# Cross attention: the value product with 32-column weights in four column groups, and the work between the groups in other places

### What does this kernel compute?

```python
q = q.reshape(b, -1, H, DK).transpose(0, 2, 1, 3)      # 16 heads, DK = 16
scores = jnp.einsum('bhqd,bhkd->bhqk', q, k) / jnp.sqrt(jnp.float32(DK))
attn = jax.nn.softmax(scores, axis=-1)                 # over the 77 rows of the context
x = jnp.einsum('bhqk,bhkd->bhqd', attn, v)
x = x.transpose(0, 2, 1, 3).reshape(b, -1, H * DK)
return jnp.matmul(x, Wo) + bo
```

### What does the change do?

The weights of the value product are now 32 columns: 16 of v and 16 of ones (the row sum comes out 16 times). The turned probabilities of both halves, 256 columns, are streamed through them. The four heads of a group use the four 32-column groups of the array (`tile_position=(0, j * WIDTH)`), so one group of heads fills the 128 partitions of one PSUM bank, transposed. ScalarE copies that bank out (`copy_mixed`, four per item), and TensorE turns it back, eight transposes of 128 x 128 per item (`turn_mixed`), after which VectorE divides as before. The steps are now ordered by group of heads and then by half. Keys and values are projected in two stages of their own, and the stages between the steps have new places on every engine, those of the two heads too. The declarations of semaphores, banks and some waits renamed after them are left out below.

```diff
@@ -1120,19 +1120,19 @@
-        def head(t, p):
-            dve.wait_ge(self.s_got[p], landed(t, p) * (H * 2))
-            wait(dve, self.s_x, t)
-            for i, s in enumerate((self.s_first, self.s_sum)):
-                for h in range(H):
-                    share = self.share[:, bass.ds((t * H + h) * 2 + i, 1)]
-                    last = nc.vector.scalar_tensor_tensor(self.sum[:, h, :], self.got[:, p, h * 2 + i, :], share,
-                                                          tile_of(self.k.x, t, h) if i == 0 else self.sum[:, h, :],
-                                                          ALU.mult, ALU.add)
-                last.then_inc(s, 1)
-                if i == 0:
-                    dve.wait_ge(s, t + 1)
+        def add(t, p, i):
+            if i == 0:
+                dve.wait_ge(self.s_got[p], landed(t, p) * (H * 2))
+                wait(dve, self.s_x, t)
+            else:
+                dve.wait_ge(self.s_first, t + 1)
+            for h in range(H):
+                share = self.share[:, bass.ds((t * H + h) * 2 + i, 1)]
+                last = nc.vector.scalar_tensor_tensor(self.sum[:, h, :], self.got[:, p, h * 2 + i, :], share,
+                                                      tile_of(self.k.x, t, h) if i == 0 else self.sum[:, h, :],
+                                                      ALU.mult, ALU.add)
+            last.then_inc(self.s_sum if i else self.s_first, 1)
@@ -1144,7 +1144,7 @@
-        return {0: [(0, place)], 3: [(1, head)], 4: [(1, statistics)], 5: [(1, finish)]}
+        return {0: [(0, place), (1, at(add, 0))], 1: [(1, at(add, 1))], 3: [(1, statistics)], 5: [(1, finish)]}
...
@@ -1202,11 +1202,12 @@
         k_diag = ph.sb("k_diag", [P, 2, C, P // DH, SC])
-        v_sb = ph.sb("v", [P, 2, HEADS, DV])
+        v_sb = ph.sb("v", [P, 2, HEADS, WIDTH])
         shifted = ph.sb("shifted", [P, 2, GROUP, SC])
         probs = ph.sb("probs", [P, 2, GROUP, SC])
         top = ph.sb("top", [P, 2, GROUP])
-        p_t = ph.sb("p_t", [P, 2, GROUP, P])
+        p_t = ph.sb("p_t", [P, 2, GROUP, S])
+        mixed = ph.sb("mixed", [P, 2, GROUPS, S])
...
@@ -1317,11 +1323,12 @@
                 first, last_ones = head.gpsimd(pool) if head is not None else ([(0, take_x)], [])
-                pipeline(pool, B, [(F, diagonal)] + first + ([(O, residual)] if biased else []) + [(O, norm)] + last_ones)
+                pipeline(pool, B, last_ones + [(F, diagonal)] + first + ([(O, residual)] if biased else []) + [(O + 1, norm)])
             @block.tensor
             def _(pe):
                 pe.wait_ge(s_w, n_w)
+                pe.wait_ge(s_set, 1)
@@ -1336,18 +1343,22 @@
-                def project_kv(t, p):
+                def project_k(t, p):
                     pe.wait_ge(s_ctx[p], landed(t, p))
                     pe.wait_ge(s_xt, t + 1)
                     for m in range(C):
                         for c in range(C):
-                            nc.tensor.matmul(ps_a[:, m * SC:(m + 1) * SC], wk[:, c, m * P:(m + 1) * P],
-                                             ctx[:, p, c, :], start=(c == 0), stop=(c == C - 1))
+                            last = nc.tensor.matmul(ps_a[:, m * SC:(m + 1) * SC], wk[:, c, m * P:(m + 1) * P],
+                                                    ctx[:, p, c, :], start=(c == 0), stop=(c == C - 1))
+                    last.then_inc(s_k_ps, 1)
+                def project_v(t, p):
+                    pe.wait_ge(s_kt, t + 1)
                     for c in range(C):
                         last = nc.tensor.matmul(ps_a[0:SC, D:2 * D], ctx[:, p, c, :], wv[:, c, :],
                                                 start=(c == 0), stop=(c == C - 1))
-                    last.then_inc(s_kv_ps, 1)
+                    last.then_inc(s_v_ps, 1)
...
@@ -1378,18 +1389,22 @@
-                def values(t, p, g):
-                    h, gg = g // GROUPS, g % GROUPS
-                    pe.wait_ge(s_pt, t * N + g + 1)
-                    if g == 0:
+                def values(t, p, gg):
+                    pe.wait_ge(s_pt, t * N + H * gg + H)
+                    if gg == 0:
                         pe.wait_ge(s_v, t + 1)
-                    if gg == 0:
-                        wait(pe, s_o, t * H + h - 1)
+                    wait(pe, s_mixed, t * GROUPS + gg)
                     for j in range(GROUP):
-                        n = gg * GROUP + j
-                        last = nc.tensor.matmul(ps_o[h][:, n * DV:(n + 1) * DV], p_t[0:SC, g % 2, j, :],
-                                                v_sb[0:SC, p, n, :], start=True, stop=True)
+                        last = nc.tensor.matmul(ps_v[j * WIDTH:(j + 1) * WIDTH, 0:S], v_sb[0:SC, p, gg * GROUP + j, :],
+                                                p_t[0:SC, gg % 2, j, :], start=True, stop=True, tile_position=(0, j * WIDTH))
+                    last.then_inc(s_mixed_ps, 1)
+                def turn_mixed(t, p, h):
+                    if h == 0:
+                        pe.wait_ge(s_mixed, t * GROUPS + GROUPS)
+                    wait(pe, s_o, t * H + h)
+                    for gg in range(GROUPS):
+                        last = nc.tensor.transpose(ps_o[:, gg * P:(gg + 1) * P], mixed[:, p, gg, h * P:(h + 1) * P], k.identity[:, :])
@@ -1413,12 +1428,14 @@
-                between = {0: [(F, turn_x)], 1: [(F, project_kv)], 2: [(F, project_q)], 3: [(O, turn_o)], 5: [(O, project_o)]}
+                between = {0: [(F, turn_x)], 1: [(F, project_k)], 2: [(O, at(turn_mixed, 0))], 3: [(F, project_q)],
+                           4: [(O, at(turn_mixed, 1))], 5: [(F, project_v)], 6: [(O, turn_o)], 7: [(O, project_o)]}
                 stages = []
                 for g in range(N):
                     stages += [(M, at(turn_probs, g)),
-                               (M if g + 2 < N else F, at(scores, (g + 2) % N)),
-                               (M if g >= 1 else O, at(values, (g - 1) % N))]
+                               (M if g + 2 < N else F, at(scores, (g + 2) % N))]
+                    if g % H == 0:
+                        stages.append((M if g else O, at(values, (g // H - 1) % GROUPS)))
...
@@ -1459,35 +1476,42 @@
                     act.wait_ge(s_pt_ps, t * N + g + 1)
-                    wait(act, s_o_ps, t * N + g - 1)
-                    nc.scalar.copy(p_t[0:SC, g % 2, :, :].rearrange("p n q -> p (n q)"),
-                                   ps_p[g % 2][0:SC, :]).then_inc(s_pt, 1)
+                    gg, h = g // H, g % H
+                    wait(act, s_mixed_ps, t * GROUPS + gg - 1)
+                    nc.scalar.copy(p_t[0:SC, gg % 2, :, h * P:(h + 1) * P],
+                                   ps_p[g % 2][0:SC, :].rearrange("p (n q) -> p n q", n=GROUP)).then_inc(s_pt, 1)
+                def copy_mixed(t, p, gg):
+                    act.wait_ge(s_mixed_ps, t * GROUPS + gg + 1)
+                    if gg == 0:
+                        wait(act, s_o_ps, (t - 1) * H)
+                    nc.scalar.copy(mixed[:, p, gg, :], ps_v[:, 0:S]).then_inc(s_mixed, 1)
                 def copy_ot(t, p):
                     act.wait_ge(s_ot_ps, t + 1)
                     wait(act, s_out, t)
                     nc.scalar.copy(o_t[:, :, :].rearrange("p c n -> p (c n)"), ps_b[:, :]).then_inc(s_ot, 1)
-                between = {0: [(F, copy_xt)], 1: [(F, copy_k)], 2: [(F, copy_q)], 3: [(O, copy_ot)]}
+                between = {0: [(F, copy_xt)], 1: [(F, copy_k)], 3: [(F, copy_q)], 6: [(O, copy_ot)]}
                 stages = []
                 for g in range(N):
                     stages += [(M if g + 1 < N else F, at(exponent, (g + 1) % N)), (M, at(copy_pt, g))]
+                    if g % H == 1:
+                        stages.append((M if g > 1 else O, at(copy_mixed, (g // H - 1) % GROUPS)))
                     stages += between.get(g, [])
                 pipeline(act, B, stages)
             @block.vector
             def _(dve):
-                for i in range(2):
-                    last = nc.vector.memset(v_sb[:, i, :, DH:DV], 1.0)
-                last.then_inc(s_ones, 1)
+                nc.vector.memset(v_sb[:, :, :, DH:WIDTH].rearrange("p a n d -> p (a n) d"), 1.0).then_inc(s_set, 1)
                 if fc is not None:
                     dve.wait_ge(s_w, n_w)
                     nc.vector.tensor_tensor(wq[:, :, :], wq[:, :, :], fc[:, :, :], ALU.mult).then_inc(s_wfc, 1)
                 def copy_v(t, p):
-                    dve.wait_ge(s_kt, t + 1)
-                    wait(dve, s_o_ps, (t - 1) * N)
+                    dve.wait_ge(s_v_ps, t + 1)
+                    wait(dve, s_mixed_ps, (t - 1) * GROUPS)
@@ -1506,7 +1530,7 @@
                             shifted[:, g % 2, :, :], src,
-                            msk[:, p, g // GROUPS, :].unsqueeze(1).to_broadcast([P, GROUP, SC]), ALU.add).then_inc(s_masked, 1)
+                            msk[:, p, g % H, :].unsqueeze(1).to_broadcast([P, GROUP, SC]), ALU.add).then_inc(s_masked, 1)
@@ -1517,10 +1541,10 @@
```

(26 more changed lines are left out.)

### What does the profiler show before the change?

The page is one execution under the profiler, slowest core; times in us unless marked ns, Lnnn a source line. Parts: engine busy times, 40 slices in busy tenths (PEclk is TensorE's granted clock), DMA queues, the critical chain, the costliest instruction groups (busy, mean ns, idle before and its releaser), DMA issues. The chain is left out here.

```text
span 3961.3 us, 70732 instructions
## 1 busy us (share of the span) xinstructions
PE 3130.6 (79%) x20792; PEld 2712.9 (68%) x20793; DVE 2764.4 (70%) x6299; ACT 1705.0 (43%) x3483; POOL 1524.5 (38%) x1786
## 2 busy tenths in 40 slices
PE   0023555999999942999799889999799999958887
PEld 0011223999898841888699878888699999946665
DVE  2747774777776356444388778888588888859997
ACT  4542673444444311444333222222244444438887
POOL 0503663444444200343266556677322212212222
PEclk9998676999999755999899999999899999979999
DMA  3201111111222112233321200000100000000000
GB/s 128 88 5 49 47 48 53 30 31 30 25 30 30 47 44 69 92 99 101 85 59 58 66 9 16 19 16 16 41 21 20 21 20 21 15 22 17 22 21 27
DMA packets 141132, 164.07 MB, mean 41 GB/s; under 512 B 41456, under 2 KB 124016, under 8 KB 140784
## 3 DMA queue, kind: packets, MB, share of 16 engines
q1 hardware_dynamic: 119920, 105.23, 8.5%
q0 software_dynamic: 21120, 57.70, 6.1%
HBM read 113.60 MB, written 49.28 MB: 41 GB/s over the span
## 5 line engine op out<-in xcount | busy, mean ns | idle before, releaser
L1391 PEld LDWEIGHTS xattn_ps_o<-xattn_v,xattn_p_t 77*128 77x128 f32 x4096 | 540.5, 192 | 70.8 <-issue 1.6
L1391 PE MATMUL xattn_ps_o<-xattn_v,xattn_p_t 77*128 77x17 f32 x4096 | 494.8, 253 | 0.0
L1458 ACT ACTIVATE xattn_probs<-xattn_shifted 128x308 f32<-128x308 f32 x512 | 235.6, 460 | 366.0 <-DVE xattn_shifted L1514 365.6
L1370 PE MATMUL xattn_ps_s<-xattn_k_diag,xattn_q_t 128*128 128x308 f32 x1024 | 353.7, 428 | 1.7 <-ACT xattn_q_t L1451 1.7
L1377 PE MATMUL xattn_ps_p<-identity,xattn_probs 128*77 128x128 f32 x2048 | 319.3, 279 | 8.9 <-ACT xattn_probs L1458 8.6
L1463 ACT COPY xattn_p_t<-xattn_ps_p 77x512 f32<-77x512 f32 x512 | 291.5, 569 | 28.8 <-PE xattn_ps_p L1377 28.8
L1377 PEld LDWEIGHTS xattn_ps_p<-identity,xattn_probs 128*77 128x77 f32 x2048 | 245.2, 149 | 31.8 <-ACT xattn_probs L1458 10.8
L1512 DVE TENSOR_REDUCE xattn_top<-xattn_ps_s 128x4 f32<-128x308 f32 x256 | 121.7, 475 | 151.8 <-PE xattn_ps_s L1370 143.4
L1824 PE MATMUL chosen_ps_h<-chosen_w,chosen_x_t 128*128 x816 | 210.6, 407 | 2.2 <-DVE chosen_x_t L1906 1.8
L1294 POOL TENSOR_TENSOR xattn_k_diag<-xattn_k_t,same_head 128x616 f32<-128x616 f32 x128 | 153.9, 1224 | 137.2 <-ACT xattn_k_t L1442 136.5
L192 POOL TENSOR_TENSOR xattn_head_rstd<-xattn_head_var,minus_half 128x2 f32<-128x2 f32 x64 | 45.3, 707 | 398.5 <-DVE xattn_head_var L176 398.5
(11 more groups left out here) (422 smaller groups left out, 8298.2 us busy)
## 6 DMA issues: line engine op xcount, KB each, us to landing
chosen_rows<-chosen_o SPq DMA_DIRECT2D x68, 256.0 KB, 2.2
ternary_experts_raw<-in_L_attn_gp_w SPq DMA_DIRECT2D x8, 1024.0 KB, 4.9
x_resident<-in_x SPq DMA_DIRECT2D x32, 256.0 KB, 2.7
x_rows<-gates_x_in SPq DMA_DIRECT2D x32, 256.0 KB, 2.1
attention_rows<-linear_out SPq DMA_DIRECT2D x32, 256.0 KB, 2.1
xattn_rows<-attention_rows SPq DMA_DIRECT2D x32, 256.0 KB, 2.7
out<-conv_x_out SPq DMA_DIRECT2D x32, 256.0 KB, 2.1
expert_rows<-experts_o SPq DMA_DIRECT2D x24, 256.0 KB, 2.1
```

What stands on the lines that cost most here:

```text
L1370: nc.tensor.matmul(ps_s[g % 2][:, 0:GROUP * SC], q_t[:, p, c, h * P:(h + 1) * P], k_diag[:, p, c, first:first + GROUP, :], start=True, sto ...
L1391: last = nc.tensor.matmul(ps_o[h][:, n * DV:(n + 1) * DV], p_t[0:SC, g % 2, j, :], v_sb[0:SC, p, n, :], start=True, stop=True)
L1458: nc.scalar.activation(probs[:, g % 2, :, :], shifted[:, g % 2, :, :], ACT.Exp).then_inc(s_p, 1)
```

### What were the times without the change?

| | before |
|---|---|
| median of 3 runs | 3961.99 us |
| the profiled execution's own time | 3963.11 us |
| span of the profile | 3961.3 us |
| PE (matmuls) busy | 3130.6 us, 79% |
| PEld (weight loads) busy | 2712.9 us, 68% |
| DVE (VectorE) busy | 2764.4 us, 70% |
| ACT (ScalarE) busy | 1705.0 us, 43% |
| POOL (GpSimd) busy | 1524.5 us, 38% |
| first and last value matmul of the first and the second cross attention together | 675.2 us, 3506.6 us |

### What happened to the run time?

The kernel now needs 4.7% less time.

| | before | after |
|---|---|---|
| median | 3962.68 us (4 runs) | 3779.03 us (4 runs) |
| ratio, 95% interval | | 0.9531 [0.952, 0.9543] |
| span of the profile | 3961.3 us | 3777.8 us |
| PE busy | 3130.6 us, 79% | 2924.8 us, 77% |
| PEld busy | 2712.9 us, 68% | 2305.7 us, 61% |

A forecast was written before the change was run, and what follows sets the result against it. TensorE was taken to bound both cross attentions. With waits, the first falls from 20.9 to 18.4 us per item (80 us) and the second from 20.6 to 19.5 (35 us): 115 us less, 3847 us, range 3785 to 3925 us.

The forecast's parts named there:

- TensorE limits both attentions before: Both cross attentions: TensorE's matmul records cover 399 and 400 of 400 us, VectorE is busy for 285 and 353.
- The value product falls from 6.9 to 2.0 to 2.7 us per item, the turn back costs 1.0 us, TensorE then needs 17.7 us: TensorE per item: eight old steps cost 6.9 us; new matmuls 2.0 to 2.7, eight transposes 1.0, total about 17.7 us.
- The 6.9 us: Old value product per item: eight steps, matmuls 0.86 us apart from the transposes behind them, fed by 0.14 us loads.
- The 20.9 us: First attention before the change: TensorE's time per item, from 306 score records in 400 us at 16 per item.
- The upper bound of 2.7 us: New value matmuls per item: 0.7 us per group of heads if its eight loads run one after another at 0.08 us.
- ScalarE stays far below: Both attentions: ScalarE gets four copies per item and does not become the limit; no time was given.
- With waits, 18.4 us in the first attention and 19.5 us in the second: Expected time per item with waits between engines: first attention saves 80 us over 32 items, second saves 35 us.
- VectorE is the next limit of the second attention: Second attention: VectorE is busy 88% of 20.6 us, 18.2 us per item, so at most 2.4 us can go.
- The strongest way to slower, column groups one after another, 4090 us: Value product: sixteen matmuls of 0.49 us plus transposes cost 8.9 us, not 6.9; 64 items, about 4090 us; slower 0.14.

### Why was the prediction right in the mechanism and too small in size?

The prediction expected 115 us, a time of 3847 us in a range from 3785 us; the kernel took 3779.0 us, 184 us less than before. The main cause of the 184 us is that the value matmuls of four heads run at the same time in four column groups. With the same number of matmuls, the same transposes back and the same places of all stages, but each head on the whole array (its 32 columns between zeros), the kernel took 4006.4 us, 227 us more than with column groups and 43 us more than before. There a group of four heads took 1.73 us of TensorE, with column groups 0.67 us. The whole way, in steps that each had a run: old product in new places 3940.3 us (-23), value product turned round but on the whole array 4006.4 us (+66), four column groups 3779.0 us (-227).

- *TensorE limits both attentions before:* right in what counts. Relieving it moved the time by what was taken off it, 3.4 us per item in the first attention. Its steady rate was TensorE's own: with the new places alone the second attention took 20.6 us per item up to the 30th output, as before. The 23 us that they gave lie at the ends of the attentions and in the first one, where VectorE of the kernel before waited for gathers now and then and the granted clock fell to 0.52 for 7 us.
- *The value product falls from 6.9 to 2.0 to 2.7 us per item, the turn back costs 1.0 us, TensorE then needs 17.7 us:* right in the sum, with luck in its terms. Measured: 4 x 0.67 = 2.7 us, 2 x 0.49 = 1.0 us for the turn back, and 17.5 us per item in the middle of the first attention, where TensorE is busy for 399 of 400 us. The 6.9 us came from one step of 0.86 us; another took 0.81 us, 6.5 us per item. The 20.9 us that they were taken from held those waits; with the new places alone, without them, an item took 20.6 us, and the two errors offset each other. The upper bound of 2.7 us held for another reason than the one given: it took the eight loads one after another, but they overlapped, eight in 0.16 us. What costs instead is, as far as the idle times of the load engine tell (0.42 and 0.41 us), the passage into and out of the column groups.
- *ScalarE stays far below:* right, 247 and 227 of 400 us.
- *With waits, 18.4 us in the first attention and 19.5 us in the second:* this is the step that failed. To TensorE's 17.7 us and VectorE's 18.2 us it added 0.7 and 1.3 us per item for waits between the engines, and counted only 80 + 35 us. Measured up to the 30th output: 17.5 and 18.4 us, with TensorE busy for 399 and VectorE for 383 of 400 us, so little was lost to waits: 0.2 us less than TensorE's 17.7 and 0.2 us more than VectorE's 18.2, in place of 0.7 and 1.3 us more; from first to last output the two attentions lost 104 and 68 us in place of 80 and 35, and 12 us more went where the two pipelines fill. The prediction gave no row for the allowance, and the change has a new order of stages, in which the waits do not come up. With the head's additions and the projection of keys and values put back into their old places, the kernel took 3840.2 us: 0.74 and 0.76 us per item came back. The largest part is the projection of keys and values in one piece with the copy of v moved back, since with the head alone put back it took 3795.9 us. In one piece it holds TensorE for 1.76 us, and VectorE ran out of scores behind it, which is about half of what the second attention lost; the other half stays open.
- *VectorE is the next limit of the second attention:* right. VectorE was busy for 383 of 400 us and waited for no other engine. Without the eight additions of the mask per item, the second attention fell from 17.90 to 17.02 us per item, the first one's 16.99, and the kernel to 3749.4 us.
- *The strongest way to slower, column groups one after another, 4090 us:* it did not happen. Its size was too large as well: with the value product on the whole array sixteen matmuls cost 0.43 us each and not 0.49, and the kernel took 4006.4 us.

Why the last two outputs of each attention come 8 us sooner with the new places alone (16.9 us in place of 25.4 and 24.5) stays open.

### What carries over to other kernels?

When an engine that is full loses work, read the next limit of each stage from the busy time of the other engines, and decide the allowance for waits from the new order of the stages, not from the old one. A projection of 1.8 us in one piece between steps of 2 us cost nothing here while its own engine was the limit (20.6 us per item in the second attention, whole or in two), and cost the next limit its input as soon as it was not: cutting it in two, with the copy of v moved, was then worth up to 0.8 us per item. A product with few columns of weights gained from column groups here only because they overlap: the turned form without them took 4006.4 us, the old form in the same places 3940.3 us.

### What did the runs show of the hardware?

Matmuls and weight loads in four column groups overlap. Eight loads of 77 x 32, with a mean of 0.108 us each, took 0.16 us together, and four heads of 256 columns took 0.67 us where the whole array took 1.73 us: 2.6 times as fast, not 4 times. The Trainium skill (TensorEngine Tiling (Array Packing), Key Properties) says that tiles load and multiply in parallel, and the trace agrees by these numbers; under Theoretical Speedup it gives up to 4 times for a dimension of at most 32, and here it was 2.6.

Into and out of the column groups the weight loads did not run ahead: the load engine stood idle for 0.42 us ahead of the value weights and for 0.41 us ahead of those of the transposes behind them, while the matmuls before them were finishing. The Trainium skill (TensorEngine Tiling (Array Packing), Key Properties) says that a change of the tiling mode drains TensorE, and these two idle times agree with it; a run that changes the mode and nothing else was not made.
